# Expert projection with the weights stationary, a ScalarE copy and three turns, in place of twelve short matmuls

## What was changed

All projections but that of the last sequence's last expert are done the other way round: the weight chunk is stationary and the 308 rows of `hidden` move, 4 matmuls in place of 12. The result, features by rows, is copied with the bias (now one value per partition) by ScalarE to `o_turned`, and three transposes bring it back to rows by features in `ps_o`. VectorE copies that to `o_sb` without a bias. The transposes of an expert stand one point after its last matmuls, and VectorE's copy one point after where it was. The bias is loaded in two forms, a transposed one for 8 experts, with single features, and the broadcast one for one expert; the clearing of `hidden` is cut to its columns past 308. The last projection keeps the old code.

```diff
-PIECES = ({j: tuple(range(4 * (j - 1), 4 * j)) for j in (1, 2, 3)}, {2: tuple(range(6)), 3: tuple(range(6, 12))})
-PIECES_LAST = {1: tuple(range(6)), 2: tuple(range(6, 12))}
+CHUNKS = {2: (0, 1), 3: (2, 3)}
+CHUNKS_LAST = {1: (0, 1), 2: (2, 3)}
...
+            def project_flat(b, e, chunks):
+
+                for c in chunks:
+                    if c == 0 and (e or later(b)):
+                        pe.wait_ge(o_copied, nth(b, E, e))
...
+                    if c % 2 == 0:
+                        pe.wait_ge(hidden_made, nth(b, 2 * E, 2 * e + c // 2 + 1))
+                    mm = nc.tensor.matmul(ps_o[:, 0:COLS], proj_sb[:, e, c, :], hidden[:, e % 2, c, 0:COLS],
+                                          start=(c == 0), stop=(c == HC - 1))
+                    if c == HC - 1:
+                        mm.then_inc(o_flat_made, 1)
+
+            def turn_back(b, e):
+
+                pe.wait_ge(o_flat_copied, nth(b, E, e + 1))
+                for part in range(PARTS):
+                    mm = nc.tensor.transpose(ps_o[0:PART, P * part:P * part + P],
+                                             o_turned[:, PART * part:PART * part + PART], ident[:, :])
+                mm.then_inc(o_made, 1)
...
                     if e > 0:
-                        project(b, e - 1, (PIECES[b + 2 < B] if nth(b, E, e) + 1 < B * E else PIECES_LAST).get(j, ()))
-                    if point == 1 and b > 0:
-                        project(b - 1, E - 1, range(HC * PARTS))
+                        project_flat(b, e - 1, (CHUNKS if e < E - 1 else CHUNKS_LAST).get(j, ()))
+                    elif b > 0:
+                        project_flat(b - 1, E - 1, CHUNKS_LAST.get(j, ()))
+                    if j == 0 and e > 1:
+                        turn_back(b, e - 2)
+                    if point == POINTS - 1:
+                        turn_back(b, E - 2)
+                    if point == 3 and b > 0:
+                        turn_back(b - 1, E - 1)
...
+            def copy_flat(b, e):
+
+                act.wait_ge(o_flat_made, nth(b, E, e + 1))
+                nc.scalar.activation(o_turned[:, 0:COLS], ps_o[:, 0:COLS], ACT.Identity,
+                                     bias=bprojT_sb[:, e:e + 1]).then_inc(o_flat_copied, 1)
...
                     e, j = divmod(point, HC)
+                    if j == 0 and e > 1:
+                        copy_flat(b, e - 2)
+                    if point == POINTS - 1:
+                        copy_flat(b, E - 2)
+                    if point == 3 and b > 0:
+                        copy_flat(b - 1, E - 1)
                     gate_copy(b, e, j)
...
+                if ends(b, e):
+                    nc.vector.tensor_tensor(o_sb[0:PART, c % OUT_RING, :, :], made,
...
+                else:
+                    nc.vector.tensor_copy(o_sb[0:PART, c % OUT_RING, :, :], made).then_inc(o_copied, 1)
...
-                    if j == 0 and e > 1:
+                    if j == 1 and e > 1:
                         copy_out(b, e - 2)
-                    if point in (0, 2) and b > 0:
-                        copy_out(b - 1, E - 2 + point // 2)
+                    if point == 0 and b > 0:
+                        copy_out(b - 1, E - 2)
+                    if point == HC and b > 0:
+                        copy_out(b - 1, E - 1)
```

More of the change, by code:

```diff
@@ L193, in banks_between, with ends @@
     return 2 if b < 2 else 1
+def ends(b, e):
+    return b == LAST and e == E - 1
 def stored(b, i):
@@ L235, in time_mix_moe @@
         bgate_sb = sb("bgate_sb", [P, E, HC])
-        bproj_sb = sb("bproj_sb", [P, E, P])
+        bproj_sb = sb("bproj_sb", [P, P])
+        bprojT_sb = sb("bprojT_sb", [P, E])
         x_in = sb("x_in", [P, 2, TILES, P])
@@ L273, in time_mix_moe @@
         hidden = sb("hidden", [P, 2, HC, SLOTS])
+        o_turned = sb("o_turned", [P, SLOTS])
         o_sb = sb("o_sb", [PART + E, OUT_RING, PARTS, P])
@@ L399, in time_mix_moe @@
         o_made = sem("o_made")
+        o_flat_made = sem("o_flat_made")
+        o_flat_copied = sem("o_flat_copied")
         o_copied = sem("o_copied")
@@ L565, in _ @@
                 sp.dma_start(bgate_sb[:, :, :], b_gate.rearrange("e a (c p) -> p e (a c)", p=P)).then_inc(small_in, 16)
-            sp.dma_start(bproj_sb[:, :, :], b_proj.rearrange("e a d -> (e a d)").partition_broadcast(P))\
+                sp.dma_start(bprojT_sb[:, :], b_proj.rearrange("e a d -> d (e a)")).then_inc(small_in, 16)
+            sp.dma_start(bproj_sb[:, :], b_proj[E - 1].rearrange("a d -> (a d)").partition_broadcast(P))\
               .then_inc(bproj_in, 16)
@@ L799, in project @@
                         mm.then_inc(o_made, 1)
+            def project_flat(b, e, chunks):
+                for c in chunks:
+                    if c == 0 and (e or later(b)):
+                        pe.wait_ge(o_copied, nth(b, E, e))
+                    elif c == 0:
+                        pe.wait_ge(proj_in, 16 * E)
+                        pe.wait_ge(x_added, step(1, 3))
+                    if c % 2 == 0:
[10 more added lines that the diff above has]
+                mm.then_inc(o_made, 1)
             def keep(q):
@@ L980, in gate_copy @@
                 if c == 0 and not later(b):
-                    act.wait_ge(small_in, 16 * 2)
+                    act.wait_ge(small_in, 16 * 3)
                 if c >= 2 or later(b):
@@ L1033, in _ @@
                 act.dma_start(lnb_sb[:, :], ln_b.rearrange("l d -> d l")).then_inc(ln_in, 16)
-            act.wait_ge(vector_consts, 2)
+            act.wait_ge(vector_consts, 3)
             nc.scalar.activation(gaps[:, 0, :, :].rearrange("p j o -> p (j o)"), decay[:, 0:TILES], ACT.Silu)
@@ L1322, in copy_out @@
                     dve.wait_ge(o_stored[c % OUT_RING], 16 * (c // OUT_RING))
[L1323 to L1326, removed]
+                made = ps_o[0:PART, 0:PARTS * P].rearrange("p (i d) -> p i d", d=P)
+                if ends(b, e):
+                    nc.vector.tensor_tensor(o_sb[0:PART, c % OUT_RING, :, :], made,
+                                            bproj_sb[0:PART, :].rearrange("p (o d) -> p o d", o=1)
+                                            .to_broadcast([PART, PARTS, P]), ALU.add)\
+                      .then_inc(o_copied, 1)
+                else:
+                    nc.vector.tensor_copy(o_sb[0:PART, c % OUT_RING, :, :], made).then_inc(o_copied, 1)
             def blank():
@@ L1454, in _ @@
             nc.vector.memset(decay[:, :], DECAY).then_inc(vector_consts, 1)
-            nc.vector.memset(hidden[:, :, :, :], 0.0).then_inc(vector_consts, 1)
-            dve.wait_ge(vector_consts, 2)
+            nc.vector.memset(hidden[:, :, :, COLS:SLOTS], 0.0).then_inc(vector_consts, 1)
+            nc.vector.memset(o_turned[:, COLS:SLOTS], 0.0).then_inc(vector_consts, 1)
+            dve.wait_ge(vector_consts, 3)
             for name, b, n in VECTOR_HEAD:
```

## What the kernel has to compute

```python
h = jnp.einsum('eti,eih->eth', einp2, w_c_fc) + b_c_fc
g = jnp.einsum('eti,eih->eth', einp2, w_gate) + b_gate
o = jnp.einsum('eth,eho->eto', jax.nn.silu(h * g), w_c_proj) + b_c_proj
...
return jnp.sum(pr[..., None] * sel, axis=1)      # two experts' rows of each token, weighted
```

## Baseline

| | before |
|---|---|
| median of three runs (their range) | 361.67 us (361.18 to 363.04) |
| span of the profiled execution | 360.4 us |
| mean granted TensorE clock | 0.975 |
| TensorE matmul busy | 325.2 us, 90% |
| VectorE busy | 269.6 us, 75% |
| ScalarE busy | 165.4 us, 46% |
| GpSimd busy | 192.1 us, 53% |
| DMA queue with the most bytes | 23.43 MB, 26.8% of 16 engines |

### One profiled run, no edit

One profiled execution on the slowest core, in us unless ns is written; L12 is line 12 of the kernel. 1 busy time (PEld: TensorE's weight loads), 2 busy tenths in 40 slices (PEclk: granted clock), 3 DMA queues, 4 the chain that ended last, 5 costly groups with the idle time before them and its releaser, 6 DMA issues.

```text
span 360.4 us, 7203 instructions
## 1 busy us (share of the span) xinstructions
PE 325.2 (90%) x2338; PEld 285.0 (79%) x2338; DVE 269.6 (75%) x893; ACT 165.4 (46%) x302; POOL 192.1 (53%) x204
## 2 busy tenths in 40 slices
PE   6969894959999999999999999999999899988980
PEld 2646553549978879999788799999999799978880
DVE  6699889697866878978787788987545788576436
ACT  1634534526554543655545446545555454554200
POOL 4064248760054553224454765846777446877852
PEclk9999897898999999999999999999999999999997
DMA  7948933342003124311111544213139312111152
GB/s 196 237 68 155 256 110 116 103 112 55 20 30 99 32 60 113 79 38 47 36 41 32 184 133 115 68 35 106 60 98 213 72 29 70 32 43 42 47 165 74
DMA packets 61246, 32.60 MB, mean 90 GB/s; under 512 B 15995, under 2 KB 58823, under 8 KB 61210
## 3 DMA queue, kind: packets, MB, share of 16 engines
q1 hardware_dynamic: 55322, 23.43, 26.8%
q0 software_dynamic: 4256, 7.94, 7.8%
q10 hardware_dynamic: 1632, 0.79, 0.8%
HBM read 19.01 MB, written 13.69 MB: 91 GB/s over the span
## 4 chain that ended last, share of the span: by engine, by line
PE 58%; DVE 15%; issue 10%; POOL 7%; DMA 6%; ACT 3%; DVEq 0%; POOLq 0%; SPq 0%; ACTq 0%
PE ps_o L795 18%; POOL slot_rows L1508 4%; DVE prod L1311 3%; PE bank L639 3%; PE bank L649 2%; PE pair0g L778 2%; PE bank L756 2%; PE bank L651 2%; PE ps_o L592 2%; PE pair1g L778 2%; PE pair0g L780 2%; PE pair0g L779 2%; PE bank L619 2%; DMA slot_in<-slot_rows 2%; PE pair0h L778 2%
## 5 line engine op out<-in xcount | busy, mean ns | idle before, releaser
L795 PE MATMUL ps_o<-proj_sb,hidden 128*104 128x128 f32 x768 | 96.4, 273 | 1.1 <-DVE o_sb L1323 1.0
L1508 POOL DMA_INDIRECT slot_rows<-x_rows,row_to x64 | 72.0, 1125 | 42.7 <-DVE prod L1311 24.8
L795 PEld LDWEIGHTS ps_o<-proj_sb,hidden 128*104 128x104 f32 x768 | 90.0, 170 | 2.7 <-ACT hidden L991 1.3
L1560 POOL DMA_INDIRECT picked<-expert_rows,row_from x48 | 50.1, 1045 | 35.3 <-DVE prod L1311 22.7
L984 ACT ACTIVATE gate_s<-pair0g,bgate_sb 128x308 f32<-128x308 f32 x64 | 33.1, 517 | 72.7 <-PE pair0g L780 71.2
L1311 DVE SCALAR_TENSOR_TENSOR prod<-pair1h,bfc_sb,gate_s 128x308 f32<-128x308 f32 x64 | 34.2, 535 | 22.7 <-ACT gate_s L984 22.5
L991 ACT ACTIVATE hidden<-prod 128x616 f32<-128x616 f32 x64 | 45.5, 711 | 9.5 <-DVE prod L1311 9.5
L1311 DVE SCALAR_TENSOR_TENSOR prod<-pair0h,bfc_sb,gate_s 128x308 f32<-128x308 f32 x64 | 34.2, 534 | 14.7 <-ACT gate_s L984 13.8
L1484 POOL TENSOR_TENSOR rstd<-shifted,power 128x4 f32<-128x4 f32 x24 | 25.2, 1055 | 37.1 <-DVE shifted L1080 36.8
L984 ACT ACTIVATE gate_s<-pair1g,bgate_sb 128x308 f32<-128x308 f32 x64 | 32.9, 515 | 24.2 <-PE pair1g L780 23.7
L778 PE MATMUL pair1g<-slotT_hi,gate_hi 128*128 128x308 f32 x64 | 25.9, 405 | 3.4 <-DVE prod L1311 3.2
(11 more groups left out here) (233 smaller groups left out, 743.3 us busy)
## 6 DMA issues: line engine op xcount, KB each, us to landing
slot_in<-slot_rows SPq DMA_DIRECT2D x20, 260.0 KB, 3.6
expert_rows<-o_sb SPq DMA_DIRECT2D x24, 156.0 KB
x_in<-in_L_attn_h SPq DMA_DIRECT2D x4, 512.0 KB, 5.5
x_rows<-in_L_ffn_w_gate SPq DMA_DIRECT2D x8, 256.0 KB, 4.1
x_rows<-in_L_ffn_w_c_fc SPq DMA_DIRECT2D x8, 256.0 KB, 4.3
proj_sb<-in_L_ffn_w_c_proj SPq DMA_DIRECT2D x8, 256.0 KB, 5.3
out<-picked SPq DMA_DIRECT2D x12, 128.0 KB, 3.0
slot_rows<-slot_in SPq DMA_DIRECT2D x5, 260.0 KB, 7.0
```

The source lines that it names most:

```text
L795: mm = nc.tensor.matmul(ps_o[0:PART, P * part:P * part + P], hidden[:, e % 2, c, PART * part:PART * part + PART], proj_sb[:, e, c, :], sta ...
L1508: nc.gpsimd.indirect_dma_start(out=slot_rows, out_offset=bass.IndirectOffsetOnAxis(ap=row_to[:, c:c + 1], axis=0), in_=x_rows[:, b, c // K ...
L1560: nc.gpsimd.indirect_dma_start(out=picked[:, j, k, :], out_offset=None, in_=expert_rows[b % 2], in_offset=bass.IndirectOffsetOnAxis(ap=row ...
```

## A guess before measuring

The prediction took TensorE to bound the kernel. From the time before it took about 5 us of the 6.5 us saved, gave back half a microsecond for collisions, and forecast 357.2 us, range 351.5 to 363.

## Measured

New time over old: 1.0385, so slower.

| | before | after |
|---|---|---|
| median of four runs (their range) | 362.06 us (361.18 to 363.04) | 376.35 us (373.98 to 377.67) |
| span of the profiled execution | 360.4 us | 372.2 us |
| TensorE matmul busy | 325.2 us, 90% | 324.1 us, 87% |
| VectorE busy | 269.6 us | 267.1 us |
| ScalarE busy | 165.4 us | 181.1 us |

The changed kernel takes 1.0385 times the time of before, with a 95% interval of 1.0348 to 1.0421. The profiled execution of after is the quickest of its four (373.98 us), so its rows show somewhat less than the loss of the medians.

The account below looks back on a forecast made before the run.

Parts of the forecast that it names:

- TensorE bounds the four periods.: Over the four periods, TensorE's own work is 58% of the chain of waits; the old projection alone holds about 65 us.
- An expert costs TensorE 2.40 us in place of 2.61.: In the projection, 4 matmuls of 308 columns (2.07 us) and three turns (0.33) replace 12 matmuls, 0.21 us less per expert.
- Of 6.5 us saved, about 5 us count.: Over 31 experts TensorE saves 6.5 us; as 65 of the old projection's 83.5 us lie on the chain, about 5 count.
- ScalarE's copies and the turns are mostly off the path.: ScalarE's 31 added copies, about 0.52 us each, 16 us in all, run beside gate and fc chunks; turns seldom wait.
- VectorE's copy gets shorter without its bias, from 0.554 to perhaps 0.5 us.: VectorE's copy of the projection's result loses its bias operand and falls from 0.554 us to perhaps 0.5.
- What is added is mostly off the path, with half a microsecond taken off for collisions.: Added copies and turns mostly stay off the chain; gate copies and late expert rows slip by tenths, costing half a microsecond.
- The strongest way to a slower kernel: ScalarE's copy heading an expert's points delays gate copy, product and matmuls, 0.3 us per expert, ending at 371 us; slower: 0.16.

## Looking back

### Why the prediction was wrong

The main cause of the slowdown: the change moved VectorE's copy out of the projection's PSUM bank one point later, behind all the VectorE work of the point at whose head it had stood. The next projection writes the same single bank, so TensorE stood waiting for the copy, 12.8 us in all against 1.0 us before. With only that copy put ahead of the other work, the changed projection took 356.77 us (0.9875 of before) instead of 376.35 (1.0385), and its wait fell to 0.6 us. With that copy put late, the old projection took 374.17 us (1.0337); its control, with the same matmul places and the copy early, took 362.51 us (0.9991).

- *TensorE bounds the four periods.* It held before: TensorE was 58% of the chain of waits. Through the change itself it held less, 47% after it, since the chain now went through VectorE at the late copies. The share alone proves little: the old projection with the copy right behind the product had 52% and was faster than before.
- *An expert costs TensorE 2.40 us in place of 2.61.* It held. On the chain of the kernel after, four records of 308 columns take 1.04 us at full clock and the three transposes (turns) 0.33, so an expert takes 2 x 1.04 + 0.33 = 2.41 us.
- *Of 6.5 us saved, about 5 us count.* The runs do not bear it out. With VectorE's copy at the same place, right behind the product, the changed and the old projection took 0.9875 (0.9821 to 0.9929) and 0.9911 (0.9880 to 0.9941) of before, 1.3 us apart. The sum had 5 less 0.5, so 4.5 us, which is more than the 4.3 us between the far ends of the two intervals. Whether less of the saving counted or the added work cost more stays open. That the changed projection with the copy moved took 356.77 us, close to the 357.2 us forecast, is luck: with the old matmuls that place of the copy alone gave 0.9911.
- *ScalarE's copies and the turns are mostly off the path.* It held as far as the waits show. ScalarE's 31 copies took 16.0 us, and with VectorE's copy out of the bank moved forward the kernel was faster than before with all of them in it. TensorE waited 0.7 us for ScalarE's copies in the changed kernel, and as much in that one. What else they may have cost is not separated from the saving of the matmuls, as said above.
- *VectorE's copy gets shorter without its bias, from 0.554 to perhaps 0.5 us.* Wrong in size: the 31 copies have a mean of 0.550 us.
- *What is added is mostly off the path, with half a microsecond taken off for collisions.* This is the step that failed: the place of one copy alone was worth 18.5 us with the new projection (1.0385 against 0.9875) and 12.5 us with the old one (1.0337 against 0.9991). It priced the duration of VectorE's copy and not its place in VectorE's order. Before, the copy stood ahead of the product of an expert's first point, and TensorE's gate matmuls two points on waited for that product anyway. So where the projection began behind these, as it mostly did in the periods of the first two sequences, the bank was free. All of the 1.0 us of waits before lies in the last two periods, where the projections began a point earlier. After, the copy stood behind all the VectorE work of that point, and nothing that TensorE waited for on its way to the projection covered it. In one expert of the kernel after, the turns were done at 144.12 us, the copy began at 147.25 us and the next projection at 147.86 us.

The Trainium skill, "PSUM — Partial Sum Buffer", section "Engine vs sequencer instructions", says that VectorE's queue is strictly first in, first out; the trace agrees, as that copy, whose data lay ready for 3.1 us, started only behind a product, a subtraction (the low half of the slot block) and statistics, which the program puts ahead of it.

The two longest waits also cost clock. Over the stretches from 120 to 160 us and from 200 to 240 us, which hold them, the granted clock was 0.96 after the change and 1.00 before, and 1.00 with the copy moved ahead. The kernel after, then before (the last three numbers are clock, DMA share and GB/s):

```profile
120.00:160.00 40.00, 36.56 (x200) 29.36 (x199) 29.30 (x90) 20.27 (x39) 14.58 (x13) 0.96 0.25 67
...
200.00:240.00 40.00, 36.32 (x193) 28.95 (x193) 29.73 (x85) 20.05 (x38) 24.34 (x22) 0.96 0.37 106
```

```profile
120.00:160.00 40.00, 39.39 (x287) 35.59 (x285) 31.55 (x95) 20.50 (x39) 14.14 (x13) 1.00 0.26 68
...
200.00:240.00 40.00, 39.22 (x301) 36.99 (x300) 33.46 (x115) 19.69 (x39) 28.17 (x28) 1.00 0.42 116
```

That is an estimated 0.04 x 80 = 3.2 us of full-speed time. Each of the two waits lasted 2.45 us. Behind the one that ended at 147.86 us the clock was 0.53 from 147.5 to 151 us, and behind the one that ended at 224.99 us it was 1.00 for another microsecond and then 0.53 from 226 to 229 us. The Trainium skill, "TensorE: Matmul & The Clock Gate", section "What's actually happening", gives two levels, 1.2 and 2.4 GHz; the projection's four records agree roughly, with 2.42 us behind the first of these waits and 1.04 us at full clock, a little over twice.

The sum of the loss comes out roughly. The copy's place was worth 18.5 us between the two kernels with the new projection (ratios 1.0385 and 0.9875), and 17.8 us between their profiled spans (372.2 and 354.4 us). The waits for the copy fell by 12.2 us as seen before matmuls, or by about 16 us as seen before weight loads (17.0 to 1.1), and the clock adds the estimated 3.2 us: 15 to 19 us.

The strongest way to a slower kernel that was named had ScalarE's added copies delay the gate copies, the products and so TensorE, to 371 us. The time was of that order, but that is luck, as the mechanism was another: TensorE's waits for products came to 3.3 us after against 4.3 us before.

### What to carry to other kernels

When a buffer is held once, price its whole turn: producer, every copy, and the place of each copy in its engine's order. A copy of 0.55 us is cheap, but if it stands behind 2 us of unrelated work, as in the wait that ended at 147.86 us, whoever needs the buffer next pays for that work. Before a consumer is moved, ask which wait used to guarantee that the buffer was free; here, in most of the first two periods, it was a product that TensorE waited for in any case.

### What the runs showed that had not been expected

Moving VectorE's copy from ahead of the product to right behind it made the old projection faster as well, to 0.9911 of before (0.9880 to 0.9941), about 3 us, although TensorE had waited only 1.0 us for that copy before. The places of the matmuls are not the reason, as they alone gave 0.9991. A product that no longer stands behind a 0.55 us copy may be ready sooner: TensorE's waits for products were 3.2 + 0.3 = 3.5 us in that kernel against 2.8 + 1.8 = 4.6 us with the copy ahead of the product and the same matmul places. That is 1.1 of the 3 us, and where the rest comes from stays open.

Dropping the bias operand from VectorE's copy out of PSUM saved nothing to speak of: a mean of 0.550 us without it, 0.554 with it.
